# Weight preparation merged into the first feed-forward of a macaron block

### What does this kernel compute?

```python
def ffn(x, W1, W2, W3):            # x: (2, 1024, 512), hidden 2048
    hidden = silu(x @ W1.T) * (x @ W3.T)
    return fwht(hidden) @ W2.T     # Walsh-Hadamard over the 2048, times 1/sqrt(2048)

x = x + 0.5 * ffn(layernorm(x), W1, W2, W3)
x = x + mixing(layernorm(x))       # w, k, v, r products, a state scan over time, Wout
x = x + 0.5 * ffn(layernorm(x), W1, W2, W3)
```

### What does the change do?

`prepare_weights` and the first `feed_forward` become one function with one block. The up products of the first eight steps (groups 0 to 3 of both chunks) are issued without their down products; the hidden parts wait in nine slots (`SLOT`), and the down products follow from step 8 on (`AFTER`). W2's four quarters are transformed during steps 0 to 7: four add/subtract stages and the split of a quarter now lie on VectorE and ScalarE alone, placed between the hidden tiles, and TensorE takes 8 instead of 16 products a quarter (`TRANSFORM_AT`). GpSimd makes the low parts of W1 and W3 from group 1 on and those of W2 from group 1 on; VectorE makes those of group 0. The loads come in the order wx/ww, x of chunk 0, group 0 of W1 and W3, the first quarter of W2. Groups 0 and 1 of the transformed W2 stay in the core, the rest goes through HBM. The 22 idle products at the start are left out. The second feed-forward is the old function cut to its one use.

The core of the diff:

```diff
+def first_feed_forward(nc, sh, x_in, w1g, w3g, w2t, wxt, ww, had_in, ident_in, gamma, beta, bw, w2p, wxw, mix_in, early,
+                       mix_w, mix_split):
...
+    STEPS = 2 * NG
+    SEQ = [(2 * a + b, c) for a in range(NG // 2) for c in range(NC) for b in range(2)]
+    AFTER = {8: (0, 1), 9: (2, 3), 10: (4, 5), 11: (6, 7, 8), 12: (9, 10), 13: (11, 12), 14: (13,), 15: (14, 15)}
+    SLOT = (0, 1, 2, 3, 4, 5, 6, 7, 8, 0, 1, 5, 4, 0, 1, 0)
...
+    STAGES = 4
...
+    UP_ON_DVE = 1
+    TRANSFORM_AT = {(3, 0): 0, (5, 0): 1, (6, 0): 2, (7, 1): 3}
+    FLY_HI_AT = {(2, 0): 0, (4, 0): 1, (5, 1): 2, (7, 0): 3}
+    UPS_HI_AT = {3: 2, 4: 3, 7: 4, 8: 5, 11: 6, 12: 7}
+    MIX_ORDER = (0, 1, 3, 2)
+    MIX_HI_AT = {12: (0,), 13: (1,), 14: (3, 2)}
...
+            load_wx(0)
+            for j in range(TPC):
+                load(x[0][:, j, :], x_v[0][:, j, :], x0_loaded[j])
+            load(ident[:, :], ident_in, ident_loaded)
+            load_wx(1)
+            load_ups(0)
+            load_quarter(0)
+            load_ups(1)
+            for half in range(2):
+                t = slice(TPC // 2 * half, TPC // 2 * (half + 1))
+                load(x[1][:, t, :], x_v[1][:, t, :], x1_loaded[half])
+            load(had_sb[:, :], had_in, had_loaded)
+            load_quarter(1)
+            for dst, src in ((sh.gamma, gamma), (sh.beta, beta), (sh.bw, bw)):
+                load(dst[:, :], src, consts_loaded)
+            sp.wait_ge(wxw_copied, KD)
+            load(wxw, wxw_sb, wxw_stored)
+            load_ups(2)
+            load_ups(3)
+            load_quarter(2)
+            load_ups(4)
+            store_quarter(0)
+            load_quarter(3)
+            load_ups(5)
+            for q in range(1, NQ):
+                store_quarter(q)
+            for b in range(2):
+                load(w2p[b], raw[b][2], direct_stored)
+            sp.wait_ge(stage_stored, 16 * HT * NQ)
+            sp.wait_ge(direct_stored, 32)
+            load_down(2)
+            load_ups(6)
+            load_down(3)
+            load_ups(7)
+            for g in range(4, NG):
+                load_down(g)
+                if g == 5:
+                    ups_lo(sp, 6, 1)
+                    load(mix_raw[0], mix_in[0], mix_loaded[0])
+            ups_lo(sp, 7, 1)
...
+            def up_low(g):
+                for m in range(2):
+                    pool.wait_ge(ups_hi, 2 * g + m + 1)
                     nc.gpsimd.tensor_tensor(w_lo[g % 2][m], raw[g % 2][m], w_hi[g % 2][m],
-                                            ALU.subtract).then_inc(up_lo if m < 2 else down_lo, 1)
+                                            ALU.subtract).then_inc(ups_lo_pool, 1)
+            def down_low(g):
+                pool.wait_ge(downs_hi, g + 1)
+                nc.gpsimd.tensor_tensor(w_lo[g % 2][2], raw[g % 2][2], w_hi[g % 2][2],
+                                        ALU.subtract).then_inc(downs_lo, 1)
+            for g in range(UP_ON_DVE, 6):
+                up_low(g)
+            for g in (1, 2, 3):
+                down_low(g)
+            up_low(6)
+            down_low(4)
+            down_low(5)
+            up_low(7)
+            down_low(6)
             for i, n in enumerate(MIX_ORDER):
                 pool.wait_ge(mix_hi, i + 1)
                 nc.gpsimd.tensor_tensor(mix_split[n][1], mix_raw[n], mix_split[n][0], ALU.subtract).then_inc(mix_lo, 1)
+                if i == 0:
+                    down_low(7)
...
+            def transform(q):
+                pe.wait_ge(fly_lo_ready, q + 1)
+                if q == 0:
+                    pe.wait_ge(had_ready, 1)
+                for part in range(NQ):
+                    if q:
+                        pe.wait_ge(copied, NQ * (q - 1) + part + 1)
+                    tiles = slice(QT * part, QT * (part + 1))
+                    nc.tensor.matmul(down[part][:, :], had_r[:, :], fly_hi[:, tiles, :], start=True, stop=False)
+                    nc.tensor.matmul(down[part][:, :], had_r[:, :], fly_lo[:, tiles, :],
+                                     start=False, stop=True).then_inc(had_done, 1)
...
+            for m in range(KD):
+                small_product(m, 0)
+            small_product(0, 1)
+            small_product(1, 1)
+            pe.wait_ge(ident_loaded, 16)
+            for j in range(TPC):
+                transposes(j, first_bank[j], j + 1, transposed)
+            small_product(2, 1)
+            small_product(3, 1)
+            pe.wait_ge(xt_ready, TPC)
+            for n in range(STEPS):
+                if n == 2:
+                    pe.wait_ge(xt_ready, 2 * TPC)
+                for h in range(HT):
+                    up(n, h)
+                    if (n, h) == (1, 0):
+                        pe.wait_ge(wxw_copied, KD)
+                        for j in range(TPC):
+                            transposes(j, down[j], TPC + j + 1, transposed)
+                    if (n, h) in TRANSFORM_AT:
+                        transform(TRANSFORM_AT[n, h])
+                for d in AFTER.get(n, ()):
+                    if d == STEPS - 1:
+                        pe.wait_ge(silu_done, HT * STEPS)
+                        for t in range(OT):
+                            transposes(t, gate[t], 2 * TPC + t + 1, own_transposed)
+                    downs(d)
...
+            def fly_high(q):
+                act.wait_ge(flown, 2 * STAGES * (q + 1))
+                if q:
+                    act.wait_ge(had_done, NQ * q)
+                nc.scalar.activation(fly_hi, fly[q % 2], ACT.Copy).then_inc(fly_hi_ready, 1)
+            def copy_out(q):
+                scale = 0.5 / H ** 0.5
+                cols = slice(q * DQ, (q + 1) * DQ)
+                act.wait_ge(had_done, NQ * q + 1)
+                first = down[0][:, :].rearrange("p (g h d) -> p g h d", g=2, h=HT)
+                nc.scalar.activation(raw[0][2][:, :, cols], first[:, 0], ACT.Copy, scale=scale)
+                nc.scalar.activation(raw[1][2][:, :, cols], first[:, 1], ACT.Copy, scale=scale).then_inc(copied, 1)
+                if q:
+                    act.wait_ge(stage_stored, 16 * HT * q)
+                for part in range(1, NQ):
+                    act.wait_ge(had_done, NQ * q + part + 1)
+                    nc.scalar.activation(out_stage[:, QT * part:QT * (part + 1), :], down[part][:, :].rearrange(
+                        "p (n d) -> p n d", d=DQ), ACT.Copy, scale=scale).then_inc(copied, 1)
...
+            up_high(0)
+            for j in range(TPC):
+                transposed_high(nc, act, sh.xt[:, 0], first_bank[j], j, transposed, j + 1).then_inc(xt_hi_ready, 1)
+            for m in range(KD):
+                act.wait_ge(wxw_done, m + 1)
+                nc.scalar.activation(wxw_sb[:, m, :], down[m][:, :], ACT.Copy).then_inc(wxw_copied, 1)
+            up_high(1)
+            act.wait_ge(had_loaded, 16)
+            nc.scalar.activation(had_r[:, :], had_sb[:, :], ACT.Copy).then_inc(had_ready, 1)
+            for n in range(STEPS):
+                if n == 8:
+                    copy_out(3)
+                    down_high(0)
+                if n in UPS_HI_AT:
+                    up_high(UPS_HI_AT[n])
+                for h in range(HT):
+                    hidden_tile(n, h)
+                    if (n, h) == (1, 0):
+                        for j in range(TPC):
+                            transposed_high(nc, act, sh.xt[:, 1], down[j], j, transposed, TPC + j + 1
+                                            ).then_inc(xt_hi_ready, 1)
+                    if (n, h) == (8, 0):
+                        down_high(1)
+                    if (n, h) in TRANSFORM_AT and n != 7:
+                        copy_out(TRANSFORM_AT[n, h])
+                    if (n, h) in FLY_HI_AT:
+                        fly_high(FLY_HI_AT[n, h])
+                for d in AFTER.get(n, ()):
+                    g, c = SEQ[d]
+                    if c and g + 2 < NG:
+                        down_high(g + 2)
+                for m in MIX_HI_AT.get(n, ()):
+                    mix_high(m)
...
+            def fly_on(q, *stages):
+                src_dst = (fly[q % 2], turn)
+                for s in stages:
+                    if s == 0:
+                        dve.wait_ge(quarter_loaded[q], 16)
+                    if s or q:
+                        dve.wait_ge(flown, 2 * (STAGES * q + s))
+                    src, dst = (src_dst[(s + i) % 2].rearrange("p (n two h) d -> p n two (h d)", two=2, h=1 << s)
+                                for i in range(2))
+                    for i in range(2):
+                        nc.vector.tensor_tensor(dst[:, :, i], src[:, :, 0], src[:, :, 1],
+                                                (ALU.add, ALU.subtract)[i]).then_inc(flown, 1)
+            def fly_low(q):
+                dve.wait_ge(fly_hi_ready, q + 1)
+                if q:
+                    dve.wait_ge(had_done, NQ * q)
+                nc.vector.tensor_tensor(fly_lo, fly[q % 2], fly_hi, ALU.subtract).then_inc(fly_lo_ready, 1)
```

(319 more changed lines are left out.)

428 lines of the change are left out of this document (151 added, 277 removed).

### What does the profiler show before the change?

How to read it: one execution, slowest core, us unless ns; L and a number is a source line. 1 busy time by engine, 2 the same in 40 slices (tenths; PEclk the granted TensorE clock), 3 DMA queues, 4 the chain that set the end, 5 groups by cost and what they waited for, 6 DMA issues and landing times. The chain is left out here.

```text
span 529.9 us, 6519 instructions; the slowest of 8 cores (527.9 to 529.9 us)
## 1 busy us (share of the span) xinstructions
PE 495.4 (93%) x2572; PEld 417.2 (79%) x2572; DVE 287.2 (54%) x441; ACT 166.1 (31%) x254; POOL 165.4 (31%) x76
## 2 busy tenths in 40 slices
PE   2795589999999999999999999999999999899997
PEld 2363468888888888888888888898888888799996
DVE  4999953334223343233332478997876302677654
ACT  1225535212222122230233232234213213464641
POOL 0694306113111131120313560202422002366550
PEclk9898699999999999999999999999999999999999
DMA  7997451503003030030220400400000004266431
GB/s 207 271 286 241 160 158 41 198 1 119 1 0 120 0 120 1 0 120 0 80 79 2 158 1 1 135 1 1 1 2 0 1 16 144 84 235 228 135 115 40
DMA packets 29374, 46.42 MB, mean 88 GB/s; under 512 B 1440, under 2 KB 18080, under 8 KB 29088
## 3 DMA queue, kind: packets, MB, share of 16 engines
q1 hardware_dynamic: 29344, 46.01, 27.2%
HBM read 40.24 MB, written 5.77 MB: 87 GB/s over the span
## 5 line engine op out<-in xcount | busy, mean ns | idle before, releaser
L778 DVE TENSOR_TENSOR ffn_hid<-ffn_silu,ffn_lin 128x512 f32<-128x512 f32 (+1 forms) x48 | 28.7, 597 | 124.3 <-PE ffn_lin L661 115.3
L633 POOL TENSOR_TENSOR ffn_wb<-raw,ffn_wb 128x1024 fp32r<-128x1024 f32 x20 | 49.2, 2463 | 118.2 <-ACT ffn_wb L728 118.2
L633 POOL TENSOR_TENSOR wb<-raw,wb 128x1024 fp32r<-128x1024 f32 x16 | 38.8, 2427 | 86.4 <-ACT wb L728 86.4
L791 DVE TENSOR_TENSOR x<-x,ffn_down 128x512 f32<-128x512 f32 x80 | 53.7, 683 | 21.0 <-PE ffn_down L683 21.0
L716 ACT ACTIVATE ffn_hid_hi<-ffn_hid 128x512 fp32r<-128x512 f32 (+1 forms) x48 | 26.9, 561 | 111.1 <-DVE ffn_hid L778 111.1
L780 DVE TENSOR_TENSOR ffn_hid_lo<-ffn_hid,ffn_hid_hi 128x512 fp32r<-128x512 f32 (+1 forms) x48 | 41.8, 871 | 30.1 <-ACT ffn_hid_hi L716 30.1
L1031 PE MATMUL mix_pj<-xt,mix_w 128*128 128x256 f32 (+1 forms) x336 | 56.2, 320 | 1.3 <-PEq L522 1.3
L711 ACT ACTIVATE ffn_silu<-ffn_gate 128x512 f32<-128x512 f32 (+1 forms) x48 | 25.0, 520 | 88.4 <-PE ffn_gate L661 88.4
L1031 PEld LDWEIGHTS mix_pj<-xt,mix_w 128*128 128x128 f32 x336 | 47.4, 190 | 5.5 <-issue 1.7
L659 PE MATMUL ffn_gate<-xt,wb 128*128 128x512 f32 (+1 forms) x96 | 34.2, 356 | 2.9 <-PEq L202 2.1
L661 PE MATMUL ffn_gate<-xt,wb 128*128 128x512 f32 (+1 forms) x96 | 34.0, 354 | 0.0
(11 more groups left out here) (136 smaller groups left out, 1062.8 us busy)
## 6 DMA issues: line engine op xcount, KB each, us to landing
raw<-in_w1g SPq DMA_DIRECT2D x16, 512.0 KB, 4.8
raw<-in_w3g SPq DMA_DIRECT2D x16, 512.0 KB, 5.8
raw<-w2p SPq DMA_DIRECT2D x16, 512.0 KB, 6.6
w2p<-fly SPq DMA_DIRECT2D x8, 512.0 KB, 4.9
fly<-in_w2t SPq DMA_DIRECT2D x3, 1024.0 KB, 11.8
x<-in_x SPq DMA_DIRECT2D x2, 1024.0 KB, 12.6
fly<-in_w2t SPq DMA_DIRECT2D x2, 512.0 KB, 6.7
wx_sb<-in_wxt SPq DMA_DIRECT2D x2, 512.0 KB, 10.4
```

The source lines that it names most:

```text
L633: nc.gpsimd.tensor_tensor(w_lo[g % 2][m], raw[g % 2][m], w_hi[g % 2][m], ALU.subtract).then_inc(up_lo if m < 2 else down_lo, 1)
L778: nc.vector.tensor_tensor(hid[:, h, :], silu[:, h, :], lin[h][:, 0:width], ALU.mult).then_inc(hid_done, 1)
L791: nc.vector.tensor_tensor(xt, xt, down[t][:, :], ALU.add).then_inc(added, 1)
```

### What were the times without the change?

| | |
|---|---|
| time, two runs | 532.98 and 570.01 us |
| the profiled execution, its time | 531.75 us |
| span of the slowest core in it (core 1; the cores: 527.9 to 529.9) | 529.9 us |
| PE busy | 495.4 us (93%) |
| DVE, ACT, POOL busy | 287.2, 166.1, 165.4 us |
| hidden tile: product on DVE, high part on ACT, low part on DVE, mean of one | 597, 561, 871 ns |
| granted PE clock in forty slices | 0.9, 0.8, 0.9, 0.8, 0.6, then 0.9 or more (the digit 9) to the end |

### What was expected?

TensorE was taken to bound the kernel from the first up product to the mixing, mostly waiting before that. The terms -41.5 + 7 + 7 gave about -27, from 532 to 505 us, 80% between 496 and 521.

### Faster or slower?

Faster: a run takes 4.3% less time than it did.

| | before | after |
|---|---|---|
| time, lowest and median of the undisturbed runs | 531.4, 532.4 us | 508.6, 509.4 us |
| median of all runs | 551.9 us | 510.6 us |
| ratio after to before | | 0.957 (95% interval 0.955 to 0.959) |
| core 4: first up product, mixing's first product, end of the span | 67.8, 334.8, 529.6 us | 25.2, 311.3, 506.2 us |

The account below looks back on a forecast made before the run.

Parts of the forecast that it names:

- The earlier start: Prologue before the first up product: without W2's transform there, it starts near 28 us instead of 69.6, -41.5 us.
- The transform's products: TensorE's busy stretch of up products: W2's transform comes back into it as 32 products at 0.217 us, +7 us.
- Chunk 1's transposes: First feed-forward: the transposes of chunk 1 add +2 us.
- VectorE's waits: Steps 2 to 7: VectorE needs some 78 us with GpSimd's interference against TensorE's 73; +5 us, mostly ahead of the third transform.
- The sum: Whole kernel: -41.5 us for the earlier start, +7 and +7 given back, about -27 us.
- The base: Time before the change from which the forecast counted: 532 us, falling to 505 us.
- The other side: Steps 0 to 8 stretch by 35 us or more, stage operations at 1.7 to 2.2 us, queues stalling: 540 us; slower: 0.04.

### Why was the prediction right or wrong?

The main cause of the outcome, 0.957 of the time before: the first up product comes 42.6 us earlier (25.2 instead of 67.8 us on core 4), because W2's transform is made beside the up products; 19.0 us of it are given back in the first feed-forward. With the same operations put ahead of the up products again, nothing of the gain is left: the first up product comes at 94 us, and the ratio is 1.047.

- **The earlier start** (-41.5 us, from 69.6 to 28) came to -42.6 on core 4, and in part by luck: the 69.64 us were core 1's, core 4 of the kernel before starts at 67.76, and the changed one starts at 25.2 us, not at 28. The two differences nearly cancel. The loads were priced well; the last of W1 and W3's group 0 had landed when ScalarE took it at 18.97 us, against 18.5 forecast.
- **The transform's products** (+7) came to 7.3, 32 at 0.227 us. The pace of 0.217 us that the prediction read counted 16 short transposes among its 226 products; its 73 us for TensorE over steps 2 to 7 (320 products) go with 0.227, at 0.217 they would be 69.
- **Chunk 1's transposes** (+2) waited 2.0 us, for the norm on VectorE. In the run in which VectorE made the low parts of three groups, group 1 among them, this wait is gone, so it is put down to GpSimd's work on group 1, and the prediction counted GpSimd's interference only over steps 2 to 7.
- **VectorE's waits** (+5, mostly ahead of the third transform) is the first step that missed: 8.0 us, 4.4 of them ahead of the third transform. The mechanism was named rightly and its size was not. The prediction gave GpSimd's interference 6 us (72 to 78) over steps 2 to 7, at most 1.68 us for a stage operation. Two stage operations beside GpSimd took 6.75 us instead of 2.35, and two groups of low parts cost VectorE 8.7 us ahead of the third transform alone; all 32 stage operations took 52.8 us instead of 38. The mean of 1.68 us in the kernel before was itself a mixture of hindered and free operations, of 1.2 to 3.4 us. With GpSimd's low parts of groups 2 to 4 nearly left out, the waits of TensorE fell from 10.0 to 3.5 us and the ratio to 0.940; so most of the waits were this interference and not VectorE's own work.
- **Left out of the sum**: the products behind a long wait run at the lower clock, 1.7 us for eight of them behind the wait of 4.38 us. The kernel before lost 1.4 us in this way at its first up products, so the outcome owes little to it.
- **The sum**, -27 us: measured is -23, on core 4 -42.6 + 19.0 = -23.6. Of the 19.0 us, 7.3 are products and 10.0 waits, where the prediction had 7 and 7.
- **The base**, "from 532 to 505 us", is the second step that missed: 532 is the lower of the two times before, 532.98 and 570.01 us, and the prediction left the other one out. Beside 532 us the measured ratio stands for 509 us; beside the middle of the two, 551.5, it stands for 527.7 us, above the range of 496 to 521. What the profile had shown was a ratio, 505 to 532 or 0.949, and the range should have covered both times before.
- **The other side** (540 us, if every stage operation goes at the contended price) did not come: GpSimd stands beside the stage operations for four groups only, 20 of the 32 operations went at 1.2 us, and the waits of TensorE stayed at 10.0 us.

### What carries over to other kernels?

Here work that stood in a prologue in which the leading engine waits was worth moving under that engine's busy stretch even though the helper beside it, VectorE, then ran nearly full: 42.6 us were won for 19.0. Price two engines that slow each other by the time they overlap, not by a mean over both cases: two low parts on GpSimd cost VectorE 4.3 us, and VectorE made them itself in 2.45, so handing this work from the full engine to its neighbour cost time. With the low parts of three groups made by VectorE the ratio was 0.946 instead of 0.957. And look at what the first products behind a wait cost as well: eight of them took 3.5 us instead of 1.8 behind a wait of 4.38 us.

### What did the runs show of the hardware?

A stage operation of VectorE (two float32 inputs from SBUF, 128x1024) takes 1.19 us alone. Beside a group's two low parts on GpSimd, which take 2.5 us each in the second feed-forward, the operations of VectorE lose 4.3 us in all, nearly the time that GpSimd would need by itself, and GpSimd needs 2.9 to 3.7 us instead of 2.5. The two engines nearly take turns. The Trainium skill says why this can be ("SBUF — State Buffer", section "SBUF: two separate sides"): VectorE and GpSimd share a pair of ports as an exclusive lock, held for a whole instruction, which a VectorE operation with two SBUF inputs meets against a GpSimd operation that reads SBUF. By that, two low parts of 2.5 us would hold VectorE up by about 5 us, an estimate from the page's rule and the duration above; the trace, with 4.3, nearly agrees. In the run with the low parts of groups 2 to 4 nearly left out it does not: two low parts of 128x32 stand in GpSimd's record for 2.13 us beside four stage operations, which took 4.88 us instead of 4.75, so VectorE was not held up for the whole time that the record shows:

```profile
77.78 4.88 DVE L660 TENSOR_TENSOR early<-early 128x1024 f32<-128x1024 f32 x4
78.17 2.13 POOL L416 TENSOR_TENSOR ffn_wb<-raw,ffn_wb 128x32 fp32r<-128x32 f32 x2 [9.45 <-ACT ffn_wb L546]
```

TensorE's clock: behind waits of 1.26 and 1.70 us the eight products of a transform took 2.0 us, at 2.4 GHz after the first. Behind the wait of 4.38 us they took 3.5 us at 1.2 GHz (granted clock 0.53 from 111.4 to 115 us). Behind a wait of 3.13 us, in the run with three groups' low parts made by VectorE, thirteen products went at that level, and the mean granted clock from 104 to 111 us was 0.58 (the first number behind the five pairs):

```profile
104.00:111.00 7.00, 6.76 (x18) 5.34 (x19) 6.10 (x7) 3.08 (x6) 0.00 (x0) 0.58 0.20 57
```

The shorter of the two waits was followed by the longer slow stretch; these runs do not show what sets its length.
